# Two-layer graph attention on eight cores: two inputs laid side by side per transfer, a semaphore per tile of layer 2's projection

**Trace summary.** How to read it: one execution, slowest core, us unless ns; L and a number is a source line. 1 busy time by engine, 2 the same in 40 slices (tenths; PEclk the granted TensorE clock), 3 DMA queues, 4 the chain that set the end, 5 groups by cost and what they waited for, 6 DMA issues and landing times.

```text
span 94.6 us, 1894 instructions; the slowest of 8 cores (92.1 to 94.6 us)
## 1 busy us (share of the span) xinstructions
PE 88.3 (93%) x458; PEld 71.1 (75%) x458; DVE 77.8 (82%) x328; ACT 69.8 (74%) x206; POOL 18.5 (20%) x31
## 2 busy tenths in 40 slices
PE   6999989999999997999999997999999999999860
PEld 2369758687888866778888877888887988887550
DVE  0191798999789859999999998999999989992980
ACT  4018879548498289999999999899999997316210
POOL 5042898996400500030000000000000000000000
PEclk9999999999999999999999999999999999999999
DMA  2989999600004662000430000720010010210033
GB/s 19 304 143 253 314 298 290 237 17 0 0 5 88 135 178 43 3 7 2 139 83 0 0 0 2 192 36 0 0 62 0 0 55 0 73 48 0 0 111 111
DMA packets 3962, 7.69 MB, mean 81 GB/s; under 512 B 592, under 2 KB 1776, under 8 KB 3952
## 3 DMA queue, kind: packets, MB, share of 16 engines
q1 hardware_dynamic: 3808, 7.57, 29.4%
q10 hardware_dynamic: 144, 0.00, 0.1%
HBM read 6.51 MB, written 1.06 MB: 80 GB/s over the span
## 4 chain that ended last, share of the span: by engine, by line
PE 33%; DVE 9%; DMA 6%; issue 4%; ACT 3%; DVEq 1%; ACTq 0%
PE bank L1132 11%; PE bank L1121 9%; PE bank L996 7%; PE bank L1155 6%; DMA src<-columns 5%; DVE y L709 3%; ACT y L439 2%; DMA columns<-rows 1%; DVE y L698 1%; DVE xl L154 1%; DVE y L727 1%; DVE xl L235 1%; ACT y L453 1%; DVE y L275 0%; DVE rden L703 0%
## 5 line engine op out<-in xcount | busy, mean ns | idle before, releaser
L1056 PE MATMUL bank<-w_sb,hT 128*128 128x256 f32 (+3 forms) x104 | 24.0, 374 | 0.8 <-DVE hT L157 0.8
L1056 PEld LDWEIGHTS bank<-w_sb,hT 128*128 128x128 f32 x104 | 18.6, 190 | 4.0 <-issue 1.6
L433 ACT ACTIVATE y<-src,cols 128x256 f32<-128x256 f32 x32 | 15.6, 520 | 2.2 <-DMA src<-columns 2.2
L439 ACT ACTIVATE y<-y,shift 128x256 f32<-128x256 f32 x32 | 16.3, 516 | 0.0
L1121 PE MATMUL bank<-p1T,xl 128*128 128x256 f32 x64 | 16.2, 383 | 0.0
L1132 PE MATMUL bank<-w_sb,h2T 128*128 128x258 f32 x64 | 15.6, 381 | 0.0
L698 DVE CUSTOM_DVE_ANT_0 y<-y,far 128x256 f32<-128x256 f32 x32 | 13.1, 417 | 1.6 <-ACT y L433 1.4
L996 PE MATMUL bank<-ident,y 128*128 128x128 f32 x80 | 12.2, 277 | 0.9 <-DVE xl L154 0.5
L1132 PEld LDWEIGHTS bank<-w_sb,h2T 128*128 128x128 f32 x64 | 11.7, 190 | 1.6
L1121 PEld LDWEIGHTS bank<-p1T,xl 128*128 128x128 f32 x64 | 11.5, 190 | 1.6 <-issue 0.2
L996 PEld LDWEIGHTS bank<-ident,y 128*128 128x128 f32 x80 | 9.3, 141 | 4.3 <-DVE y L709 1.9
(11 more groups left out here) (73 smaller groups left out, 132.1 us busy)
## 6 DMA issues: line engine op xcount, KB each, us to landing
src<-columns SPq DMA_DIRECT2D x4, 512.0 KB, 5.1
x_sb<-inputs SPq DMA_DIRECT2D x4, 256.0 KB, 6.3
adj_sb<-inputs SPq DMA_DIRECT2D x4, 256.0 KB, 9.2
out<-x_sb SPq DMA_DIRECT2D x7, 128.0 KB, 1.9
w1T_wide<-inputs SPq DMA_DIRECT2D x1, 576.0 KB, 9.0
w_sb<-inputs SPq DMA_DIRECT2D x1, 520.0 KB, 10.3
w_sb<-inputs SPq DMA_DIRECT2D x1, 516.0 KB, 12.1
a_b<-inputs SPq DMA_DIRECT2D x1, 384.0 KB, 12.3
```

Source lines behind the costliest of these rows:

```text
L433: act.activation(y1[slot(g, hd, Y1_SLOTS)][:, t, :], src1[g % 2][:, hd, :], ACT.Prelu, bias=cols1[g][:, 1, hd, t:t + 1], alpha=SLOPE).then ...
L439: act.activation(y[:, t, :], y[:, t, :], ACT.Exp, bias=shift1[g][:, hd, t:t + 1], scale=-1.0, accum_out=den1[g][:, hd, t:t + 1]).then_inc( ...
L1056: last = pe.matmul(dst, hT[n][g % 2][:, c, t * P:(t + 1) * P], w[n][:, c, columns], start=(c == 0), stop=(c == KC - 1))
```

**Timings so far.**

| what | value |
|---|---|
| time, median of 2 runs | 96.16 us (95.53 to 96.79) |
| the profiled execution | 96.29 us |
| its span, slowest core (core 6) | 94.6 us |
| spans of the eight cores | 92.1 to 94.6 us |
| PE, DVE, ACT, POOL busy | 93%, 82%, 74%, 20% |
| granted TensorE clock, every core | 1.000 |
| all input and output DMA | 7.69 MB, 3962 packets |

**Computes.**

```python
# 32 graphs, 256 nodes, 256 features; adj int32 [32, 256, 256]
h = relu(layernorm(x))
x = x + leaky(softmax_masked(s_i + s_j) @ (h @ W))             # layer 0: one head, mask adj > 0
h = relu(layernorm(x))
# layer 1: 4 heads of 128 features, mask adj > 0 or self
xl = h @ W1;  e = leaky_relu(asrc + adst);  h = elu(softmax(e) @ xl + b1)
# layer 2: one head of 256 features, the same mask
xl = h @ W2;  e = leaky_relu(asrc + adst);  h = softmax(e) @ xl + b2
return x + h
```

**Patch.** x1 with adj0, x2 with adj1, and adj2 with adj3 are laid beside each other in DRAM and in SBUF, so that each pair is one transfer of 128 pieces of 4 KB, with one semaphore for both members. Six loads become three. x0 and x3 stay transfers of their own. In layer 2 the one semaphore of a graph that counted both copies of the projection becomes one for each tile, and the bank waits on TensorE name only the tile that held the bank. `xl2` and `p2T` have three buffers in place of two.

```diff
+        x_adj = [sb(f"x_adj{g}", [P, T * D + T * NN]) for g in range(2)]
+        adj_adj = sb("adj_adj", [P, 2 * T * NN])
...
-        xl2 = copies(2, "xl2_", [P, T, 2 + D + 1])
+        xl2 = copies(XL2_SLOTS := 3, "xl2_", [P, T, 2 + D + 1])
-        p2T = copies(2, "p2T", [P, T, T, P])
+        p2T = copies(P2T_SLOTS := 3, "p2T", [P, T, T, P])
...
+        def adj_there(eng, g):
+            eng.wait_ge(x_adj_in[g] if g < 2 else adjs_in, 16)
...
         def x_there(eng, g, t):
-            eng.wait_ge(*((x_first[g], 16) if g in LOADED_BY_HALVES and t == 0 else (x_in[g], 16)))
+            if t == 0 and g in LOADED_BY_HALVES:
+                eng.wait_ge(x_first[g], 16)
+            else:
+                eng.wait_ge(x_adj_in[g - 1] if 1 <= g <= 2 else x_in[g], 16)
...
         def xl2_out(eng, g, t, b):
-            if g >= 2:
-                eng.wait_ge(o2_ps, count(g - 2, T))
+            if g >= XL2_SLOTS:
+                eng.wait_ge(o2_ps, count(g - XL2_SLOTS, T))
             eng.wait_ge(xl2_ps, count(g, H))
-            copy(eng, xl2[g % 2][:, t, 0:2 + D], bank[b][:, 0:2 + D]).then_inc(xl2_ready[g], 1)
+            copy(eng, xl2[g % XL2_SLOTS][:, t, 0:2 + D], bank[b][:, 0:2 + D]).then_inc(xl2_ready[t][g], 1)
...
+        def load_x_adj(eng, g):
+            eng.dma_start(x_adj[g][:], beside[g]).then_inc(x_adj_in[g], 16)
+
+        def load_adjs(eng):
+            eng.dma_start(adj_adj[:], beside[2]).then_inc(adjs_in, 16)
...
             load_x(sp, 0)
             load_w(sp, 0)
-            load_x(sp, 1)
-            load_adj(sp, 0)
-            load_x(sp, 2)
-            load_adj(sp, 1)
+            load_x_adj(sp, 0)
+            load_x_adj(sp, 1)
             load_x(sp, 3)
             load_w1T(sp)
             load_w(sp, 1)
-            load_adj(sp, 2)
-            load_adj(sp, 3)
+            load_adjs(sp)
             load_w(sp, 2)
             load_a2_b2(sp)
...
             def spread_2(g, b, *before):
-                pe.wait_ge(xl2_ready[g], T)
+                for t_ in range(T):
+                    pe.wait_ge(xl2_ready[t_][g], 1)
...
-            turn_1(1, 3, 7, (xl2_ready[0], 2))
+            turn_1(1, 3, 7, (xl2_ready[0][0], 1))
...
-            out_1(1, 3, 5, (xl2_ready[0], 2))
+            out_1(1, 3, 5, (xl2_ready[1][0], 1))
...
-            spread_2(1, 2, (xl2_ready[1], 2))
-            xl2_head(2, 0, 5, 7, (p1T_by_act, 9), (xl2_ready[1], 2))
+            spread_2(1, 2, (xl2_ready[1][1], 1))
+            xl2_head(2, 0, 5, 7, (p1T_by_act, 9), (xl2_ready[0][1], 1))
...
-            turn_1(3, 3, 7, (xl2_ready[2], 2))
-            out_2(1, 1, 5, (xl2_ready[2], 2))
+            turn_1(3, 3, 7, (xl2_ready[1][2], 1))
+            out_2(1, 1, 5, (xl2_ready[0][2], 1))
...
-            turn_2(3, 1, 7, (xl2_ready[3], 2))
-            out_2(3, 0, 0, (xl2_ready[3], 2))
+            turn_2(3, 1, 7, (xl2_ready[1][3], 1))
+            out_2(3, 0, 0, (xl2_ready[0][3], 1))
```

More of the change, by code:

```diff
@@ L34, in count, with gat_kernel @@
     return g * each + (each if part is None else part)
-def gat_kernel(nc, x, adj, w0, w1, w1T, w2, vectors, vectors2, columns, out):
-    G, (_, T, D) = len(x), x[0].shape
+def gat_kernel(nc, x, beside, w0, w1, w1T, w2, vectors, vectors2, columns, out):
+    (_, T, D), G = x[0].shape, out.shape[0]
     NN = T * P
@@ L42, in gat_kernel @@
     F = P
-    assert T == 2 and KC == 2 and H == 4 and adj[0].shape == (P, T, NN)
+    assert T == 2 and KC == 2 and H == 4
     HALF = H // 2 * F
@@ L75, in gat_kernel @@
         ones = nc.const_aps.tensor(1.0, [P, BANK_COLUMNS], BF16)
-        x_sb = copies(G, "x_sb", [P, T, D])
-        adj_sb = copies(G, "adj_sb", [P, T, NN], I32)
+        x_adj = [sb(f"x_adj{g}", [P, T * D + T * NN]) for g in range(2)]
+        adj_adj = sb("adj_adj", [P, 2 * T * NN])
+        x_sb = [sb("x_sb0", [P, T, D])[:]] + [a[:, 0:T * D].rearrange("p (t f) -> p t f", t=T) for a in x_adj] + [sb("x_sb3", [P, T, D])[:]]
+        adj_sb = [a.bitcast(I32).rearrange("p (t n) -> p t n", t=T) for a in
+                  [a[:, T * D:] for a in x_adj] + [adj_adj[:, 0:T * NN], adj_adj[:, T * NN:]]]
         far_sb = copies(G, "far", [P, T, NN + P], BF16)
@@ L116, in gat_kernel @@
         bank = [ctx.enter_context(nc.psum_tensor(f"bank{b}", [P, BANK_COLUMNS], F32)) for b in range(BANKS)]
-        x_first, x_in, adj_in = each_graph("x_first"), each_graph("x_in"), each_graph("adj_in")
+        x_first, x_in, x_adj_in, adjs_in = each_graph("x_first"), each_graph("x_in"), [sem(f"x_adj_in{g}") for g in range(2)], sem("adjs_in")
         w_in, w1T_in = [sem(f"w{i}_in") for i in range(3)], sem("w1T_in")
@@ L142, in gat_kernel @@
         e1_ready, clamped, h2T_ready = sem("e1_ready"), sem("clamped"), sem("h2T_ready")
-        xl2_ps, xl2_ready, bc2_ps = sem("xl2_ps"), each_graph("xl2_ready"), sem("bc2_ps")
+        xl2_ps, xl2_ready, bc2_ps = sem("xl2_ps"), [each_graph(f"xl2_ready{t}_") for t in range(T)], sem("bc2_ps")
         y2_ready, s2_ready, lowered2 = sem("y2_ready"), sem("s2_ready"), each_graph("lowered2_")
@@ L182, in far_of @@
         def far_of(eng, g):
-            eng.wait_ge(adj_in[g], 16)
+            adj_there(eng, g)
             eng.tensor_scalar(far[g], adj_sb[g][:], 0.0, -FAR, ALU.is_le, ALU.mult).then_inc(far_ready[g], 1)
@@ L222, in residual @@
         def residual(eng, g):
-            eng.wait_ge(x_in[g], 16)
+            x_there(eng, g, T - 1)
             eng.wait_ge(pos_ready, count(g))
@@ L294, in load_x @@
             eng.dma_start(x_sb[g][:], x[g]).then_inc(x_in[g], 16)
-        def load_adj(eng, g):
-            eng.dma_start(adj_sb[g][:], adj[g]).then_inc(adj_in[g], 16)
+        def load_x_adj(eng, g):
+            eng.dma_start(x_adj[g][:], beside[g]).then_inc(x_adj_in[g], 16)
+        def load_adjs(eng):
+            eng.dma_start(adj_adj[:], beside[2]).then_inc(adjs_in, 16)
         def load_w(eng, i):
@@ L452, in prelu_2 @@
                 act.wait_ge(bc2_ps, count(g))
-                act.activation(y2[g % 2][:, t, :], bank[b][:, 0:NN], ACT.Prelu, bias=xl2[g % 2][:, t, 1:2],
+                act.activation(y2[g % 2][:, t, :], bank[b][:, 0:NN], ACT.Prelu, bias=xl2[g % XL2_SLOTS][:, t, 1:2],
                                alpha=SLOPE).then_inc(y2_ready, 1)
             def exp_2(g, t, b):
-                if g >= 2:
-                    act.wait_ge(o2_ps, count(g - 2, T, t + 1))
+                if g >= P2T_SLOTS:
+                    act.wait_ge(o2_ps, count(g - P2T_SLOTS, T, t + 1))
                 act.wait_ge(p2T_ps, count(g, T, t + 1))
                 src = bank[b][:, 0:NN].rearrange("s (a p) -> s a p", a=T)
-                act.activation(p2T[g % 2][:, :, t, :], src, ACT.Exp).then_inc(p2T_ready, 1)
+                act.activation(p2T[g % P2T_SLOTS][:, :, t, :], src, ACT.Exp).then_inc(p2T_ready, 1)
             load_vec(act)
@@ L1136, in spread_2 @@
             def spread_2(g, b, *before):
-                pe.wait_ge(xl2_ready[g], T)
+                for t_ in range(T):
+                    pe.wait_ge(xl2_ready[t_][g], 1)
                 free(before)
-                spread(bank[b], lambda t: xl2[g % 2][:, t, 0:1]).then_inc(bc2_ps, 1)
+                spread(bank[b], lambda t: xl2[g % XL2_SLOTS][:, t, 0:1]).then_inc(bc2_ps, 1)
             def turn_2(g, t, b, *before):
@@ L1148, in out_2 @@
             def out_2(g, t, b, *before, columns=slice(0, D + 1)):
-                if g < 2 and t == 0:
-                    pe.wait_ge(fixed_ready, 3)
-                pe.wait_ge(xl2_ready[g], T)
+                if g < XL2_SLOTS and t == 0:
+                    pe.wait_ge(fixed_ready, 1 + XL2_SLOTS)
+                for t_ in range(T):
+                    pe.wait_ge(xl2_ready[t_][g], 1)
                 pe.wait_ge(p2T_ready, count(g, T, t + 1))
@@ L1154, in out_2 @@
                 for st in range(T):
-                    last = pe.matmul(bank[b][:, columns], p2T[g % 2][:, st, t, :], xl2[g % 2][:, st, 2:][:, columns],
+                    last = pe.matmul(bank[b][:, columns], p2T[g % P2T_SLOTS][:, st, t, :], xl2[g % XL2_SLOTS][:, st, 2:][:, columns],
                                      start=(st == 0), stop=(st == T - 1))
@@ L1310 @@
     }
-    laid_out = ("x0", "vectors", "w0", "x1", "adj0", "x2", "adj1", "x3", "w1T", "w1", "adj2", "adj3", "w2", "vectors2")
+    laid_out = ("x0", "vectors", "w0", "x1_adj0", "x2_adj1", "x3", "w1T", "w1", "adj2_adj3", "w2", "vectors2")
     def pieces(c):
         of_graphs = {f"{name}{g}": whole[c * own + g] for name, whole in (("x", xs), ("adj", adjs)) for g in range(own)}
-        return {name: np.ascontiguousarray({**shared, **of_graphs}[name]) for name in laid_out}
+        flat = {name: a.view(np.float32).reshape(P, -1) for name, a in of_graphs.items()}
+        beside = {f"{a}_{b}": np.concatenate([flat[a], flat[b]], axis=1) for a, b in (("x1", "adj0"), ("x2", "adj1"), ("adj2", "adj3"))}
+        return {name: np.ascontiguousarray({**shared, **of_graphs, **beside}[name]) for name in laid_out}
```

(2 more changed lines are left out.)

**After the run.** Run time went up by 0.91%.

| | before | after |
|---|---|---|
| time, median | 96.80 us (42 runs) | 97.24 us (43 runs) |
| ratio to before, 95% interval | | 1.0091 (1.0068 to 1.0115) |
| the profiled execution, its span | 96.29 us, 94.6 us | 96.87 us, 95.1 us |
| spans of the eight cores | 92.1 to 94.6 us | 92.2 to 95.1 us |

A forecast was written before the change was run, and what follows sets the result against it. Input arrival and a ScalarE chain were taken to bound the first 12 us, TensorE about 57 to 86 us. The sum was 96.16 + 0.5 - 0.7 = 95.96; the prediction was 95.9 us, range 94.9 to 97.1.

The forecast's parts named there:

- how late x1 would be: First 12 us, ScalarE's start on x1: near 8.3 us with the shared semaphore, 0.6 us late.
- where the semaphores win: TensorE at 57.26 us, weight loads idle 0.89 us and products 0.52: with its own semaphore the call starts in that gap.
- 4 KB pieces and one issue less return half of the delay: Early loads: of the 1.1 us x1 would be late at the old rate, about half comes back.
- 0.5 us of the delay through: From x1's late start on ScalarE, 0.5 us was taken to reach the end, since some slack lies behind it.
- x2 without a wait of its own: VectorE's first use of x2 at 10.23 us: x2 with adj1 lands close to it, adding no wait.
- the semaphores' 0.7 us reach the end: TensorE from about 57 us: the stretch behind the gap moves forward 0.5 to 0.9 us, taken as 0.7 off the time.
- The way to a slower kernel that the forecast named as the strongest: Early loads and VectorE after 57 us: full 1.1 us lost, semaphores return nothing; 97.3 us, over 98 if x2 is waited for.

**Why the prediction was wrong.**

The forecast was 95.9 us, no real difference: 0.5 us lost by the loads, 0.7 us won by the semaphores. Measured was a ratio of 1.0091 (1.0068 to 1.0115), 97.24 us against 96.80. Of the miss in microseconds, 0.64 is that the kernel before itself measured 96.80 in the long series and 96.16 in the two runs that the forecast began with. The rest is the sign and the size of the change.

**The main cause.** The kernel lost 0.9% because x1 and x2 cannot be used until the adj beside them has landed as well, and what the semaphores gained hardly reached the slowest core. With only the pairs in, the kernel took 1.0129 of before (1.0107 to 1.0151). With the old loads and nothing but an added wait for the adj it took 1.0109 (1.0060 to 1.0159). With x1, adj0, x2 and adj1 loaded apart again, each out of an array of its own, and everything else of the change kept, it took 0.9998 (0.9961 to 1.0036). The Trainium skill, "DMA: Bandwidth & Descriptors", "Why a DMA increments its semaphore by 16 and not by 1", says that only the full count of 16 means that all the data has landed. By that rule the traces agree: ScalarE took up x1 at a median of 8.37 us when it waited for one count over 512 KB, and at 7.72 before. How much is x1's and how much x2's stays open, as no run held only one of them by an added wait.

**The sum in place of the forecast's.** The pairs alone raised the mean of the slowest core by 1.05 us (94.15 to 95.20), and the semaphores alone lowered it by 0.18 (94.15 to 93.97). The difference, 0.87 us, is the measured 0.9%. The forecast had 0.5 and 0.7.

**About right: how late x1 would be, and where the semaphores win.** The forecast let ScalarE start on x1 0.6 us late; it was 0.65 in the medians of the eight cores. There is luck in that. The reason given, that 4 KB pieces and one issue less return half of the delay, is not borne out: the pairs landed at medians of 8.3 and 8.0 us in two profiled executions, and adj0 alone at 7.9 to 8.8 in five. And in another execution of the kernel before ScalarE started on x1 at 7.35, not 7.72. The gain was where the forecast put it and as large: TensorE's idle 0.52 us ahead of graph 1's last turn in layer 1 went on every core, and the turn moved forward by 0.68 us against the product ahead of it, where 0.7 was forecast.

**The step that failed first: "0.5 us of the delay through".** With the pairs alone this term was 1.05 us in the mean of the slowest core, and 1.2 us by the ratio of the times. It was sized from one core's rows, where x1 was 0.4 us early for its reader. For a usual core it was not far off: cores at full clock took 93.93 us in the mean with the pairs alone, 0.67 more than before, and 0.54 more with the added wait alone. But the time is set by the slowest of eight cores. With the cores of lowered clock left out, the slowest core still lost 0.71 us; the rest came with those cores.

**The step that failed second: "x2 without a wait of its own".** The forecast read one core, on which x2 was in time. In the kernel before two other cores already waited for x2, for 0.7 and 1.2 us. In the kernel after it was three, for 0.2 to 0.3 us, and with the added wait alone three, for 0.4 to 0.9. With x1 free again and x2 still paired, VectorE waited up to 2.1 us for x2 and the kernel took 1.0096 (1.0066 to 1.0127) of before.

**The step that was missing: TensorE's clock.** When x comes late TensorE has less to do, and then its clock falls to 1.2 GHz for a stretch: on one core with the added wait, where ScalarE had waited 1.46 us for x1, TensorE was busy 0.27 of 1.00 us from 9 to 10 us and ran at a granted clock of 0.51 from 11.3 to 14.7. 41 of 304 core executions of the kernel after had a mean granted clock under 0.99, against none of 400 of the kernel before. Such a core took 95.12 us in the mean, the others 93.75. The Trainium skill, "TensorE: Matmul & The Clock Gate", "Part 1: The HAM clock gate", says that the clock follows how busy TensorE has lately been; the rows agree. How much of the 0.9% is the clock's is not settled. Executions of the kernel after with no such core took nearly as long as those with one (97.08 and 97.15 us), and over all 44 of its executions it is 97.08 and 97.36. The kernel that read x and adj as halves of common 4 KB rows took 1.0103 of before with a clock under 0.99 in only 1 of 48 core executions, so a loss of this size can come without the clock.

**The step that failed third: the semaphores' 0.7 us reach the end.** Alone they took 0.9993 (0.9958 to 1.0028) of before. The mean core span fell by 0.46 us, the slowest core's by 0.18. About 0.15 us goes on every core with one more wait in each of layer 2's last products. The rest is kept or lost by one transfer, the broadcast by DMA of graph 3's columns, which ScalarE needs at about 63 us. Its issue, at 24.6 to 25.0 us behind the landing of the same broadcast for graph 0, does not move with the semaphores. Without the finer semaphores every core ended 61.0 to 61.2 us after the landing of graph 0's broadcast: 24 cores in three profiled executions, two of the kernel before and one of it with the added wait. In the five profiled kernels that have them, 35 of 40 cores ended 60.4 to 60.6 us after it. The other five are the ones on which graph 3's broadcast landed latest behind graph 0's, by 29.6 to 30.3 us: they ended 60.8, 61.0, 61.1, 61.5 and 61.7 us after it, so they kept about half of the gain or nothing. On each of these five ScalarE took up graph 3's columns 0.07 us after they landed; two of them are the slowest cores of the kernel after. All five were the slowest or second slowest core of their execution. A core with slow broadcasts is late by them already (5.1 to 5.7 us for graph 0's on these five, 3.3 to 4.5 on most others), and on it the gain is lost too. What makes a broadcast slow was not looked into.

The way to a slower kernel that the forecast named as the strongest gave 97.3 us: the pair lands no sooner than adj0 did, the whole 1.1 us passes, and VectorE takes the semaphores' gain away after 57 us. The size is near what happened, in part by luck, as the kernel before itself measured 0.64 us more. On the slowest core most of the gain was indeed lost, but to a wait of ScalarE for a broadcast and not to VectorE.

**What to carry to other kernels.**

Put into one transfer only what has the same first reader, or what is needed later than the whole can land. adj2 with adj3 was free; x with adj cost 1.2 us, because one count then covers an input that lands at 7.0 us and is wanted at once, and one that lands at 8.8. Judge a delay at the start on every core, not on the profiled slowest one. The worst core sets the time, and a gain in the middle that only brings forward an engine which waits again for something unmoved is not a gain. Here the slowest cores were those with the slowest broadcasts, and the gain of the semaphores was lost on just these.

**What the runs showed of the hardware.**

Pieces of 4 KB did not move the early bytes faster. x2 with adj1 landed at a median of 10.1 us (10.0 with the pairs alone), and adj1 alone, the last of the same bytes, at 10.3 before, 10.2 in a second execution of the kernel before, and 9.7 with the semaphores alone. The Trainium skill, "Perfetto Trace Analysis", "DMA Optimizations", says that going from 2 KB to 4 KB or 8 KB can improve throughput dramatically, and also that smaller chunks may let some of the data start sooner. For pieces of 2 KB among transfers of 256 KB on all eight cores the measurement shows no such gain. It agrees with the second sentence, as x1 alone landed at 7.0 us and its pair at 8.3, though the page says this of DMA engines that are generally idle, and here their busy share was 0.93 from 11.3 to 14.7 us on one core of the kernel before.

Reading 2 KB out of each row of 4 KB in DRAM, in place of whole rows of 2 KB, went with a later x2, at a median of 10.0 us against 9.0, and a later fourth of the four loads, at 10.7 against 9.9, with the same bytes, order and destinations. This is one profiled execution of each. With whole rows x2 landed at medians of 8.9 to 9.4 us in five profiled executions, and x1, the first of the four, came no later with the half rows (6.1 against 6.7 us). Time went from 0.9998 to 1.0103 of before.

TensorE's clock fell a while after a stretch of little work, not in it: busy 0.27 of 1.00 us from 9 to 10 us and half clock from 11.3 in one case, busy 1.21 of 3.40 us from 11.3 to 14.7 and half clock from 15.1 in another.

The 512 KB broadcast of graph 0's columns by DMA took 3.4 to 5.2 us from issue to landing on the eight cores of the kernel before. Every core's span was the time of that landing plus 61.0 to 61.2 us.
